# Selecting per-token W0 matrices on TensorE with 0/1 stationaries, in place of masked sums on VectorE

## What was changed

The table is loaded once: partition j*32 + c holds row c of the kinds j, 4 + j, 8 + j and 12 + j, with a row of the unit matrix behind them: 5 x 32 values for each partition where there were 17 x 32. VectorE adds the unit matrix to every kind (`w0eye`), ScalarE makes its high part and VectorE its low part (`w0parts`). The 0/1 mask now says for each of the core's 16 items whether a partition block holds its kind; times the unit matrix this gives 0/1 matrices of 128x128, four for each group (`w0pick`, by the same engines in the same split as before). TensorE multiplies them with the two parts (`take_w0`), adding over k in a PSUM bank, 64 columns wide; VectorE adds the high and low halves (`w0_sum`) and spreads them as before. The warm-up goes from 7 matmuls to 4 and one more behind the first group's selection. TensorE's order is now selection of groups 0, 1, 2, layer 0 of groups 0 and 1, selection of group 3, layer 0 of groups 2 and 3.

```diff
--- before.py
+++ after.py
@@ constants @@
-WARM = 7
+WARM = 4
+KP = P // CH
+KG = NA0 // KP
-    w0t = given("w0t", [P, CH * KINDS])
+    w0t = given("w0t", [P, (KG + 1) * CH])
-        w0raw, w0i = place("w0raw", [P, CH, KINDS], F32), place("w0i", [P, G, P], F32)
-        chosen0, w0sel = place("chosen0", [P, G, KINDS], F32), place("w0sel", [P, G, CH], F32)
+        w0raw, w0i = place("w0raw", [P, KG + 1, CH], F32), place("w0i", [P, G, P], F32)
+        w0eye, w0parts = place("w0eye", [P, KG, CH], F32), place("w0parts", [P, KG, 2, CH], R32)
+        chosen0, w0sel = place("chosen0", [P, KG, NB], F32), place("w0sel", [P, G, CH], F32)
@@ pick_w0 @@
-            return engine.tensor_tensor(w0pick[:, g], w0raw[:], chosen0[:, g, :].unsqueeze(1).broadcast_to([P, CH, KINDS]), ALU.mult)
+            return engine.tensor_tensor(
+                w0pick[:, g].rearrange("p k (j c) -> p k j c", c=CH), chosen0[:, :, g * GB:(g + 1) * GB].unsqueeze(3).broadcast_to([P, KG, GB, CH]),
+                w0raw[:, KG, :].unsqueeze(1).unsqueeze(1).broadcast_to([P, KG, GB, CH]), ALU.mult)
+        def taken_w0(g):
+            return (turn[g] if g < 3 else rank)[:, 0:2 * CH]
@@ scalar @@
             nc.scalar.activation(lead[:], tm[:, 0:1], ACT.Copy)
+            act.wait_ge(s_w0eye, 1)
+            copy(w0parts[:, :, 0, :], w0eye[:], s_w0h)
             x1_high(0)
@@ vector @@
-                dve.wait_ge(s_pick_pool if g in POOL_PICK else s_pick_dve, g // 2 + 1)
-                nc.vector.tensor_reduce(w0sel[:, g, :], w0pick[:, g], axis=mybir.AxisListType.X, op=ALU.add).then_inc(s_summed, 1)
+                dve.wait_ge(s_taken, g + 1)
+                nc.vector.tensor_reduce(w0sel[:, g, :], taken_w0(g).rearrange("p (two d) -> p d two", two=2),
+                                        axis=mybir.AxisListType.X, op=ALU.add).then_inc(s_summed, 1)
...
-            nc.vector.memset(chosen0[:, :, NA0:KINDS], 1.0)
+            dve.wait_ge(d_w0, 16)
+            nc.vector.tensor_tensor(w0eye[:], w0raw[:, 0:KG, :], w0raw[:, KG, :].unsqueeze(1).broadcast_to([P, KG, CH]), ALU.add).then_inc(s_w0eye, 1)
+            dve.wait_ge(s_w0h, 1)
+            low(w0parts[:, :, 1, :], w0eye[:], w0parts[:, :, 0, :], s_w0l)
             dve.wait_ge(d_ids, 16)
-            nc.vector.tensor_tensor(chosen0[:, :, 0:NA0], idt[:, I_C0:I_C0 + G].unsqueeze(2).broadcast_to([P, G, NA0]),
-                                    idt[:, I_KIND:I_KIND + NA0].unsqueeze(1).broadcast_to([P, G, NA0]), ALU.is_equal).then_inc(s_chosen0, 1)
+            nc.vector.tensor_tensor(chosen0[:], idt[:, I_C0:I_C0 + NB].unsqueeze(1).broadcast_to([P, KG, NB]),
+                                    idt[:, I_KIND:I_KIND + KG].unsqueeze(2).broadcast_to([P, KG, NB]), ALU.is_equal).then_inc(s_chosen0, 1)
...
-            indices(idx2, I_C2, Q, I_P2, RK)
-            dve.wait_ge(d_w0, 16)
             dve.wait_ge(s_chosen0, 1)
             pick_w0(nc.vector, 0).then_inc(s_pick_dve, 1)
-            w0_sum(0)
-            w0_plus(0)
-            w0_sum(1)
+            indices(idx2, I_C2, Q, I_P2, RK)
             pick_w0(nc.vector, 2).then_inc(s_pick_dve, 1)
-            w0_plus(1)
-            w0_sum(2)
-            w0_sum(3)
-            w0_plus(2)
-            w0_plus(3)
+            for g in range(G):
+                w0_sum(g)
+                w0_plus(g)
@@ tensor @@
+            def take_w0(g):
+                if g == 0:
+                    pe.wait_ge(s_w0l, 1)
+                pe.wait_ge(s_pick_pool if g in POOL_PICK else s_pick_dve, g // 2 + 1)
+                for k in range(KG):
+                    last = mm(taken_w0(g), w0pick[:, g, k, :], w0parts[:, k].rearrange("p two d -> p (two d)"), k == 0, k == KG - 1)
+                last.then_inc(s_taken, 1)
...
+            def warm():
+                mm(rank[:, 0:QT], tm[:, 0:P], tm[:, 0:QT], True, True)
             for _ in range(WARM):
-                mm(rank[:, 0:QT], tm[:, 0:P], tm[:, 0:QT], True, True)
-            for g in range(G):
-                layer0(g)
+                warm()
+            take_w0(0)
+            warm()
+            take_w0(1)
+            take_w0(2)
+            layer0(0)
+            layer0(1)
+            take_w0(3)
+            layer0(2)
+            layer0(3)
```

## The computation

```python
# x: [128, 32, 512]; weights: [16, 32, 32]; ids in 0..15
x = x + einsum('bct,bcd->bdt', x, weights[itok_B_0_15])      # layer 0
# layer 1: low rank, A and B chosen by itok_B_3_7
Bx = einsum('bni,bri->bnr', x, B[ids1]); x = x + einsum('bnr,bor->bno', Bx, A[ids1])
# layer 2: gated MLP of width 1376, each weight with an adapter chosen by itok_B_2_6
x = x + down(silu(gate(x)) * up(x))
# layer 3: session MLP 32 -> 64 -> 32 with exact gelu, channel and time masks
x = x + L3(x)
```

## Where the time went without the edit

| what | us |
|---|---|
| median of 3 runs | 161.06 (160.96 to 161.95) |
| the profiled execution | 160.74 |
| its span, slowest core (core 6) | 159.2 |
| spans of the eight cores | 157.7 to 159.2 |
| TensorE matmul busy | 150.1 (94%) |
| VectorE busy | 88.1 (55%) |
| ScalarE busy | 72.7 (46%) |
| GpSimd busy | 70.2 (44%) |

### Profiler output for the unedited kernel

How to read it: one execution, slowest core, us unless ns; L and a number is a source line. 1 busy time by engine, 2 the same in 40 slices (tenths; PEclk the granted TensorE clock), 3 DMA queues, 4 the chain that set the end, 5 groups by cost and what they waited for, 6 DMA issues and landing times.

```text
span 159.2 us, 2601 instructions; the slowest of 8 cores (157.7 to 159.2 us)
## 1 busy us (share of the span) xinstructions
PE 150.1 (94%) x828; PEld 129.1 (81%) x828; DVE 88.1 (55%) x134; ACT 72.7 (46%) x122; POOL 70.2 (44%) x64
## 2 busy tenths in 40 slices
PE   5689999999899999999999999999999999999980
PEld 4488989888788888888888888888887888888960
DVE  1788438744376966708159742151420374969873
ACT  3034694566308356089932430434423103695550
POOL 3717258728888888130365230333323040034361
PEclk9999999999999999999999999999999999999999
DMA  3956977999999957251034031010000000000113
GB/s 96 229 151 156 202 236 143 281 283 351 313 212 292 329 141 154 63 135 65 5 85 112 0 103 62 4 49 2 0 0 2 4 0 0 0 0 4 66 66 132
DMA packets 6716, 18.02 MB, mean 113 GB/s; under 512 B 1216, under 2 KB 1616, under 8 KB 6448
## 3 DMA queue, kind: packets, MB, share of 16 engines
q1 hardware_dynamic: 4864, 11.46, 24.6%
q0 software_dynamic: 1696, 6.37, 15.0%
q10 hardware_dynamic: 144, 0.04, 0.2%
HBM read 16.81 MB, written 1.05 MB: 112 GB/s over the span
## 4 chain that ended last, share of the span: by engine, by line
PE 78%; DMA 10%; POOL 4%; issue 3%; DVE 1%; ACT 1%; SPq 1%; DVEq 0%; ACTq 0%; POOLq 0%
PE turn L909 47%; PE xp L909 21%; PE rank L909 8%; DMA xraw<-x 5%; DMA aguraw<-agu_t,idx 5%; POOL adraw L396 1%; PE xp L999 1%; POOL actr L413 1%; POOL btl L413 1%; PE turn L918 1%; POOL aguraw L396 1%; DVE gh L860 1%; DVE gl L660 1%; ACT bth L484 0%; DVEq L100 0%
## 5 line engine op out<-in xcount | busy, mean ns | idle before, releaser
L909 PE MATMUL turn<-xth,wgh 128*128 128x512 f32 (+1 forms) x88 | 34.6, 393 | 0.0
L909 PE MATMUL turn<-xth,wgl 128*128 128x512 f32 (+1 forms) x88 | 34.5, 392 | 0.0
L909 PE MATMUL turn<-xtl,wgh 128*128 128x512 f32 (+1 forms) x88 | 34.3, 390 | 0.0
L909 PE MATMUL xp<-wdh,actr 128*128 128x512 f32 (+3 forms) x98 | 28.1, 371 | 0.6 <-POOL actr L413 0.6
L678 DVE TENSOR_TENSOR actf<-turn,sil 128x512 f32<-128x512 f32 (+1 forms) x11 | 7.6, 692 | 37.4 <-PE turn L909 37.4
L413 POOL TENSOR_TENSOR actr<-actf,actr 128x512 fp32r<-128x512 f32 (+1 forms) x11 | 15.3, 1394 | 25.7 <-ACT actr L484 25.7
L413 POOL TENSOR_TENSOR btl<-btraw,bth 128x512 fp32r<-128x512 f32 (+1 forms) x11 | 14.8, 1344 | 23.9 <-ACT bth L484 23.8
L512 ACT ACTIVATE sil<-turn 128x512 f32<-128x512 f32 (+1 forms) x11 | 6.5, 595 | 32.5 <-PE turn L909 32.5
L909 PEld LDWEIGHTS xp<-wdh,actr 128*128 128x128 f32 (+1 forms) x98 | 17.3, 189 | 3.5 <-issue 0.7
L909 PEld LDWEIGHTS turn<-xtl,wgh 128*128 128x128 f32 (+1 forms) x88 | 16.3, 185 | 3.8
L660 DVE TENSOR_TENSOR wgl<-wgraw,wgh 128x1024 fp32r<-128x1024 f32 (+1 forms) x11 | 14.3, 1303 | 8.3 <-ACT wgh L484 7.4
(11 more groups left out here) (148 smaller groups left out, 281.1 us busy)
## 6 DMA issues: line engine op xcount, KB each, us to landing
wgraw<-wgu_t SPq DMA_DIRECT2D x10, 512.0 KB
wdraw<-wd_t SPq DMA_DIRECT2D x10, 256.0 KB
xraw<-x SPq DMA_DIRECT2D x2, 512.0 KB, 7.3
out<-fo SPq DMA_DIRECT2D x3, 256.0 KB, 2.1
wgraw<-wgu_t SPq DMA_DIRECT2D x1, 384.0 KB
w0raw<-w0t SPq DMA_DIRECT2D x1, 272.0 KB, 3.3
b1raw<-b1t SPq DMA_DIRECT2D x1, 256.0 KB, 8.6
a1raw<-a1t SPq DMA_DIRECT2D x1, 256.0 KB, 8.8
```

Source lines behind the costliest of these rows:

```text
L909: return nc.tensor.matmul(dst, stat, mov, start=start, stop=stop, skip_group_check=True)
```

## Forecast, written ahead of the run

The prediction took the TensorE stream as the limit, so the gather's gain of 0.9 us would not be paid out: 161.06 us less about 0.35 us gives 160.7 us, with a range from 159.6 to 161.8 us.

## Timing with the edit

Slower: a run takes 1.5% more time than it did.

The changed kernel takes 163.89 us (median of 4 runs, 163.33 to 163.98), the kernel before 161.5 us beside it (median of 4, 160.96 to 162.6). The ratio is 1.0148, with a 95% interval from 1.0103 to 1.0193: slower by about 1.5%, where 160.7 us was predicted. The profiled execution took 163.33 us. Ratios are taken from executions in which neither die ended over 1% later than the other; the changed kernel with 7 warm-ups was caught mostly in executions of the other kind, the profiled one too, so of its times only the lowest is read.

What follows compares the result with a forecast made beforehand.

Steps and rivals of the forecast that it cites:

- small gain of 0.35 us: Whole kernel: everything behind the transpose at 20.41 us moves earlier with it, taking about 0.35 us off 161.06 us.
- its clock is full from the start: TensorE over the whole span: busy 94% of it, with its clock at full rate from the start.
- The load: Table ahead of x, 272 KB to 80 KB: 1.0 us less, x near 9.5 us, gather landing near 19.3 us.
- The start of layer 0: First product on x, behind three selection batches and a warm-up matmul: about 8.3 us where it was 7.98 us.
- the products of the mask: W0 work on VectorE and GpSimd: unit matrix, high and low parts ahead delay the products by about 0.5 us.
- The second pair of transposes: TensorE behind layer 0: the transpose at 20.41 us comes 0 to 0.8 us earlier, limited by the TensorE stream.
- The named way to a slower kernel: High and low parts delay products by a microsecond, layer 0's later groups wait, it ends near 13.6 us: 161.7 us.

## Review

### Why the prediction was wrong

The predicted time was 160.7 us, by a small gain of 0.35 us; the change cost 1.5% (161.5 to 163.89 us). The main cause is TensorE's clock: with fewer warm-up matmuls ahead, five of eight cores ran the first half of layer 0 at half rate.

**The step that failed: "its clock is full from the start".** The prediction took TensorE's clock from the profile's column, which says full level throughout, and charged all matmuls around the change at full-rate durations. The cut from 7 warm-up matmuls to 4 ahead of the selection it put at nothing. The kernel before's own rows say otherwise: one record of its warm-up takes 0.63 us at first and some 0.38 us once full rate has come, and on three of its eight cores full rate came only after 5.6 us, when four warm-ups are over. After the change five of eight cores ran the first half of layer 0 at half rate: 3.34 to 3.76 us for 16 records, against 2.02 us on the other three. On the core that was slowest for this reason alone, selection, warm-up and layer 0 together end at 15.60 us against 12.57 us on an undisturbed core, 3.03 us later, and its span is 161.5 against 158.5 us, 3.0 us longer. The shortest proof is a pair on one chip: the changed kernel with the table's load padded to its old 272 KB takes 165.01 us with 4 warm-ups and 163.15 us with 7, half rate on all eight cores with the one and on none with the other. Of the 2.85 us by which the first of the two is slower than the kernel before (162.16 us beside them), the three warm-ups give back 1.86 us. The Trainium skill, TensorE: Matmul & The Clock Gate, What's actually happening, says that "the default state is throttled, and activity releases the throttle"; the traces agree on the first part, as the second to sixth warm-up records take 0.63 us each on every core, where one takes 0.38 us at full rate. On the second they agree only in part: on one core of the changed kernel TensorE was busy without a break from 5 to 13 us, and its matmuls stayed at half rate.

**Why the old kernel bears it better.** With 5 warm-ups in place of 7 and nothing else changed, the kernel before ran layer 0 partly at half rate too, on four of eight cores (5.2 to 5.5 us for its 32 records, where 3.8 us is full rate), yet took only 0.5% longer (interval 0.1 to 0.9%), and the execution with those four cores took 160.72 us, no more than the kernel before (160.77 us). Its layer 0 starts when x and its first matrix are there, at 7.3 to 8.1 us, and on most cores waits for sums on VectorE between the groups; at half rate it ends at 13.6 us at the latest, 0.3 us behind the latest core of the kernel before. The change puts three selections and a warm-up ahead of layer 0 on the same engine and takes most of the waits away, and layer 0 ends at up to 15.60 us. That the waits hide the slower matmuls is read from these rows and was not tried by itself.

**The load was predicted right.** 192 KB less were to bring x and the first gather about 1 us earlier. The gather is issued at 10.16 us in the median of the cores where it was issued at 11.05 us. It also pays as little as was said: the load of x left the chain that ends last, and matmuls took its place.

**The start of layer 0 came out right at full clock, by two errors that cancel.** Layer 0 was to start near 8.3 us and end at 12.3 to 13.0 us. On the three undisturbed cores it starts at 8.12 to 8.50 us and ends at 12.57 to 12.90 us. But the products of the mask were to start 0.5 us later for the unit matrix and the two parts, at about 5.5 us, and start at 4.70 to 5.08 us there; from there to layer 0 it takes 3.4 us where 2.8 us were allowed, VectorE's index work (1.0 us) and the spreading of the first matrix (0.82 us where it took 0.33 us) lying in between. The second pair of transposes, forecast 0 to 0.8 us ahead of 20.41 us, begins at 19.5 to 19.8 us, and the spans of these cores are 158.5 to 158.8 us, against a median of 159.0 us before. That is near the predicted third of a microsecond, but in the kernel before these transposes began anywhere from 19.0 to 20.4 us and the spans reached down to 157.7 us, so three cores don't show a gain.

**The named way to a slower kernel was the wrong one.** The prediction had the high and low parts hold up the products for a microsecond (161.7 us). On the eight cores the first product starts at 4.67 to 5.66 us, where it started at 4.64 to 5.79 us; nothing was held up.

**What more warm-up does not give back.** With 7 warm-ups and the small table the first half of layer 0 takes 2.03 us at most on every core, but the selection can start only when the warm-up is over: layer 0 ends at 12.6 to 13.7 us, against 12.1 to 13.3 us in the kernel before, and the lowest of four times, 161.59 us, is above the 160.77 us of the kernel before beside it. With 7 warm-ups and the padded load the kernel is 1.1% slower than the kernel before (interval 0.2 to 1.9%). So the clock is the larger part of the loss but not all of it, and with neither warm-up was the change a gain.

**A second loss, with its cause open.** On 9 of 40 profiled cores of kernels that select on TensorE (6 of 32 without the one that has 7 warm-ups and the small table), ScalarE began the high part of x's second half 0.7 to 2.4 us behind the last matmul of layer 0; on 24 cores of kernels that don't, never by over 0.4 us. It comes to 1.57 us on the slowest core of the changed kernel, but without it another core would have set a span only 0.3 us shorter (161.5 us). Gathers sent 1 to 3 us earlier in the kernel before did not bring it on. Whether it is the short matmuls, their banks or something else on TensorE was not tried.

### What to carry to other kernels

Count warm-up matmuls as work that buys a rate for what stands behind them: before any of it is cut, ask what runs next on TensorE, whether a wait would hide half-rate work there, and look at all cores, since each gets its full rate at its own moment and the slowest sets the time. Rows measured at full rate don't price a small job that is moved to TensorE right behind a warm-up. And read the rate from durations of one matmul form, not from the clock column alone: here the warm-up's own rows before the change held the warning.

### What the runs showed of the hardware that was not expected

- TensorE was busy without a break from 5 to 13 us on core 2 of the changed kernel, with selections, a warm-up and layer 0, and its matmuls stayed at half rate: 1.20 us for a warm-up's two records at 6.35 us, 3.76 us for the first half of layer 0 from 8.91 us. With two more warm-ups in between it was the same on three cores, to 13 us and beyond. That TensorE is busy did not bring full rate there.
- After four warm-ups that end at 5.3 to 5.6 us, seven cores of the changed kernel are at full rate by 6.9 us and one is not by 12.3 us, in one execution. Of the seven, the four that had it soonest (0.60 us for the first selection) lost it in layer 0, where the clock fell to 0.50 between 8 and 9 us behind a gap of 0.45 us; the three that had it last (0.87 to 0.99 us) kept it. Why is open. Seven, ending between 6.5 and 8.2 us, left every one of 32 profiled cores at full rate in layer 0 (the kernel before as it is and with earlier gathers, the changed kernel with either size of the load).
- The granted clock was shown as 1.00 over stretches where the matmuls ran at half rate: on core 2 of the changed kernel from 5 to 13 us, and in the first warm-up matmuls of every core of every kernel (1.19 us for two records, 0.59 us for two at full rate).
- A step that only waits for a matmul's signal can start 2.41 us behind that matmul's recorded end, with no releaser known to the profile.
